# A hybrid attention, state-space and feed-forward layer: projections in one transfer, folds in a row, rounding of the down weights between attention outputs, and halved tiles at the last change of pass

**Profile.** The page is one execution under the profiler, slowest core; times in us unless marked ns, Lnnn a source line. Parts: engine busy times, 40 slices in busy tenths (PEclk is TensorE's granted clock), DMA queues, the critical chain, the costliest instruction groups (busy, mean ns, idle before and its releaser), DMA issues.

```text
span 125.6 us, 2089 instructions
## 1 busy us (share of the span) xinstructions
PE 116.5 (93%) x666; PEld 77.3 (62%) x666; DVE 94.4 (75%) x226; ACT 77.6 (62%) x147; POOL 86.8 (69%) x168
## 2 busy tenths in 40 slices
PE   5997999999999999999999999989999869999970
PEld 5885468658668758745769545567446457556640
DVE  0398999919865866949797899947899946784592
ACT  2145079695875468858865278865578764579800
POOL 2246469999999888888433578889978870038831
PEclk9999999999999999999999999999999999999999
DMA  3998940000000000000000000000000000000404
GB/s 90 297 277 322 354 135 8 0 0 0 0 0 0 5 5 0 0 0 0 0 0 5 0 0 0 0 3 5 0 0 0 3 0 0 5 0 24 143 0 167
DMA packets 5682, 5.80 MB, mean 46 GB/s; under 512 B 1140, under 2 KB 5160, under 8 KB 5672
## 3 DMA queue, kind: packets, MB, share of 16 engines
q1 hardware_dynamic: 4648, 5.52, 13.3%
q10 hardware_dynamic: 960, 0.15, 0.7%
q0 software_dynamic: 64, 0.02, 0.1%
HBM read 4.63 MB, written 1.05 MB: 45 GB/s over the span
## 4 chain that ended last, share of the span: by engine, by line
PE 66%; DVE 11%; POOL 10%; ACT 4%; issue 3%; DMA 3%; SPq 0%; POOLq 0%; DVEq 0%; ACTq 0%
PE psum L1195 22%; PE psum L1211 10%; PE psum L1134 7%; PE psum L1109 7%; PE psum L1074 6%; POOL rstd L296 4%; DMA qkv_sb<-in_qkv 3%; PE psum L1067 3%; DVE stats L696 3%; PE psum L1156 2%; PE psum L1122 2%; POOL f_tail L451 2%; ACT h_rows L559 2%; ACT normed L529 2%; PE psum L1050 2%
## 5 line engine op out<-in xcount | busy, mean ns | idle before, releaser
L607 ACT ACTIVATE gated<-psum,scales 128x512 f32<-128x512 f32 x24 | 16.3, 681 | 13.1 <-PE psum L1195 13.1
L451 POOL TENSOR_TENSOR f_tail<-fused,f_head 128x512 f16<-128x512 f32 x12 | 14.1, 1173 | 12.8 <-ACT f_head L613 12.5
L1211 PE MATMUL psum<-down,f_head 128*128 128x256 bf16 x96 | 22.1, 273 | 0.5 <-POOL f_tail L451 0.5
L1211 PE MATMUL psum<-down,f_tail 128*128 128x256 bf16 x96 | 22.0, 272 | 0.0
L958 DVE SCALAR_TENSOR_TENSOR fused<-psum,up_scales_fit,gated 128x512 f32<-128x512 f32 (+1 forms) x25 | 17.8, 716 | 4.6 <-PE psum L1195 3.3
L613 ACT ACTIVATE f_head<-fused 128x512 f16<-128x512 f32 (+1 forms) x25 | 15.1, 606 | 3.4 <-DVE fused L958 3.2
L966 DVE TENSOR_TENSOR f_tail<-fused,f_head 128x512 f16<-128x512 f32 (+1 forms) x13 | 9.7, 749 | 9.2 <-ACT f_head L613 9.1
L1195 PE MATMUL psum<-h_head,up 128*128 128x512 f16 x48 | 14.3, 379 | 0.0
L1195 PE MATMUL psum<-h_tail,up 128*128 128x512 f16 x48 | 14.3, 379 | 0.0
L1195 PE MATMUL psum<-h_tail,gate 128*128 128x512 f16 x48 | 14.3, 379 | 0.0
L1195 PE MATMUL psum<-h_head,gate 128*128 128x512 f16 x48 | 14.3, 379 | 0.0
(11 more groups left out here) (167 smaller groups left out, 257.2 us busy)
## 6 DMA issues: line engine op xcount, KB each, us to landing
x_in<-in_x SPq DMA_DIRECT2D x4, 256.0 KB, 4.2
qkv_sb<-in_qkv SPq DMA_DIRECT2D x3, 256.0 KB, 4.0
gate_raw<-in_gate_w SPq DMA_DIRECT2D x1, 768.0 KB, 6.8
up_raw<-in_up_w SPq DMA_DIRECT2D x1, 768.0 KB, 8.6
down_raw<-in_down_w SPq DMA_DIRECT2D x1, 768.0 KB, 10.3
out<-x_in SPq DMA_DIRECT2D x3, 256.0 KB, 2.1
wo_sb<-in_o_proj SPq DMA_DIRECT2D x1, 256.0 KB, 5.3
down_scale_all<-in_down_scale SPq DMA_DIRECT2D x1, 128.0 KB, 10.1
```

The costliest lines, as they stand in the source:

```text
L451: pool.tensor_tensor(f_tail[:, m, :], fused[:, m % FUSED, :], f_head[:, m, :], ALU.subtract).then_inc(f_tail_by_pool, 1)
L607: act.activation(gated[:, m % 2, :], psum[:, BANK_GATE[m % 2], :], ACT.Silu, scale=gate_scales[:, m:m + 1]).then_inc(gated_ready, 1)
L1211: last = pe.matmul(down_columns(n, t), part[:, m, t * P:t * P + P], down16[:, m, :], start=(m == 0 and (t % 2 == 0 or n == 2 * B - 1) and ...
```

**Starting point.**

| | us |
|---|---|
| time, median of 3 (range) | 127.56 (127.39 to 127.65) |
| the profiled execution: time, span of its trace | 127.35, 125.6 |
| busy in the span: TensorE, VectorE, ScalarE, GpSimd | 116.5, 94.4, 77.6, 86.8 |
| first projection transfer landed, first turning | 4.93, 4.98 |
| second half of a mask of exponents of down (grid end, VectorE at 24.17) | 1.23 |
| lifting of down in two halves (VectorE at 28.41 and 29.87), first lowering (30.86) | 0.95, 0.95, 1.00 |
| last down products end, last addition ends (chain) | 120.30, 123.32 |

**Computes.**

```python
x = L0_attn_a_x                                   # 2 x 512 x 256, float32
x = x + attn(layernorm(x), qkv, o_proj, gamma, beta)   # normalises again, causal softmax, adds its input
x = x + ffn(layernorm(x))
x = x + s4d(layernorm(x))                         # convolution along the first axis, of length 2
x = x + ffn(layernorm(x))
# ffn: gate = silu((x @ fp8(gate_w)) * gate_scale); up = (x @ fp8(up_w)) * up_scale
#      (gate * up) @ fp8(down_w) * down_scale          256 -> 768 -> 256
```

**Change tried.** The three parts of qkv arrive in one transfer, o_proj comes ahead of the second half of x, and the parameter rows come over ScalarE's queue. The turnings of q, k and v follow each other, then both folds; the first g is made in two halves with v, scores and z in between. VectorE's rounding of the down weights goes in between attention outputs 2 and 6. Copies of h go by halves of the rows instead of by halves of the columns. In pass 1 GpSimd makes two f_tails instead of three, in pass 2 it waits for x3 before two of them; the first lagged product goes to VectorE. At the last change two gate and up tiles are made by halves of rows. The marking of too large weights is added to the means instead of the down scales.

```diff
-WARM_UP = 14
-WARM_BETWEEN = 8
+WARM_UP = 17
-        POOL_TAILS = [(1, 3, 4), (1, 2, 4), (1, 2, 4), (1, 3, 4)]
+        POOL_TAILS = [(1, 3, 4), (1, 4), (1, 2, 4), (1, 3, 4)]
...
             load_x(0)
-            load_chunks(qkv_sb[:, :, 0:KEY], qkv[:, 0:KEY], q_loaded)
+            load_chunks(qkv_sb[:], qkv, qkv_loaded)
             load_x(1)
-            load_chunks(qkv_sb[:, :, KEY:2 * KEY], qkv[:, KEY:2 * KEY], k_loaded)
-            load_rows(param_rows, (gamma, beta, log_dt, d_param), params_loaded)
-            load_chunks(qkv_sb[:, :, 2 * KEY:], qkv[:, 2 * KEY:], v_loaded)
+            load_chunks(wo_sb[:], o_proj, wo_loaded)
             load_x(2)
             load_x(3)
-            load_chunks(wo_sb[:], o_proj, wo_loaded)
...
# GpSimd
+                    if n == 2:
+                        pool.wait_ge(x3_ready, first + 2)
                     tail(n, POOL_TAILS[n][0])
                     inverse_std(3, first, 2, negative_mean=True)
-                    tail(n, POOL_TAILS[n][1])
+                    if n == 2:
+                        pool.wait_ge(x3_ready, first + 4)
+                        tail(n, 2)
...
# ScalarE
-                    copy_h(n)
+                    copy_h(n, 1)
...
                 head(n, 4)
+                if n < 3:
+                    copy_h(n + 1, 0)
...
# VectorE
-            grid_begin(1)
-            xn_chunk(1)
-            grid_end(1)
-            grid_begin(2)
-            v_half(0)
-            row_max(0)
-            grid_end(2)
-            row_max(1)
-            lift_down(0)
-            g_chunk(1)
-            lift_down(1)
-            lower_down(0)
-            v_half(1)
+            row_max(0)
+            row_max(1)
+            g_second_half()
+            xn_second()
+            v_half(0)
+            grid_begin(1)
+            grid_end(1)
+            grid_begin(2)
+            g_chunk()
+            v_half(1)
             for k in range(2, K):
                 row_max(k)
...
                 attention_out(k - 2)
+                if k == 2:
+                    grid_end(2)
                 if k == 4:
+                    magnitude()
+                    lift_down(0)
+                if k == 5:
+                    lift_down(1)
+                    lower_down(0)
+                if k == 6:
                     lower_down(1)
-                    magnitude()
...
                 if n in (1, 2):
+                    x2_stats(first)
                     fuse(n, 0)
-                    x2_stats(first)
...
                     x3_stats(second)
+                    if n == 1:
+                        tail(n, 2)
                     fuse(n, 4)
                     tail(n, 3)
                     fuse(n, 5)
+                    if n == 1:
+                        first_lag_tap()
+                    h_tails(n + 1, 0)
                     tail(n, 5)
...
# TensorE
-            turn_w(0, q_loaded)
-            warm_up(WARM_BETWEEN)
-            turn_w(1, k_loaded)
+            turn_w(0)
+            turn_w(1)
+            turn_w(2)
...
+            turn_z_half(0)
             fold(BANK_WQK, 0, lambda kc: w_turned[:, 1, kc, :]).then_inc(wqk_made, 1)
-            turn_z(0, (2, 3))
-            turn_w(2, v_loaded)
-            make_g(0)
             fold(BANK_WVO, 2, lambda kc: wo_sb[:, kc, :]).then_inc(wvo_made, 1)
+            make_g_half(0)
+            turn_z_half(1)
+            make_v(0, (0, 1))
...
-            turn_z(1)
-            make_v(0)
             scores(0)
-            make_g(1)
-            scores(1)
+            scores(1)
+            make_g_half(1)
+            turn_z()
+            make_v(0, (2, 3))
+            make_g()
             turn_probs(0)
...
+            def gate_up_half(n, m, half):
+                cols = HALVES[half]
+                if half == 0:
+                    pe.wait_ge(gated_ready, (n - 1) * M + (m + 5))
+                    pe.wait_ge(fused_ready, (n - 1) * M + (m + 5))
+                for part, ready in ((h_head, h_head_ready), (h_tail, h_tail_ready)):
+                    pe.wait_ge(ready, 2 * n + (half + 1))
+                    for w, banks, made in ((gate16, BANK_GATE, gate_made), (up16, BANK_UP, up_made)):
+                        for c in range(C):
+                            last = pe.matmul(column(banks[m % 2], cols.start, S // 2), w[:, c, m * P:m * P + P],
+                                             part[:, c, cols], start=(part is h_head and c == 0),
+                                             stop=(part is h_tail and c == C - 1), skip_group_check=True)
+                        if half == 1 and part is h_tail:
+                            last.then_inc(made, 1)
...
+            HALVED = [(), (), (), (0, 1)]
...
                 turn_h(n + 1, 0)
                 down(n, M - 3)
+                for m in HALVED[n + 1]:
+                    gate_up_half(n + 1, m, 0)
                 turn_h(n + 1, 1)
                 down(n, M - 2)
                 down(n, M - 1)
```

More of the change, by code:

```diff
@@ L108, in hybrid_layer @@
         pos_half = sb("pos_half", [P, M])
-        param_rows = sb("param_rows", [4 * C, P])
-        params = sb("params", [P, 4 * C])
-        gammas, betas, log_dts, d_params = (params[:, C * n:C * n + C] for n in range(4))
+        param_rows = sb("param_rows", [3 * C, P])
+        params = sb("params", [P, 3 * C])
+        gammas, betas, d_params = (params[:, C * n:C * n + C] for n in range(3))
         scale_rows = sb("scale_rows", [2 * M, P])
@@ L184, in hybrid_layer, with tail_count @@
         tanh_in, tanh_out, trig_in, trig_out, magnitude_ready, taps_ready = sem("tanh_in"), sem("tanh_out"), sem("trig_in"), sem("trig_out"), sem("magnitude_ready"), sem("taps_ready")
-        POOL_TAILS = [(1, 3, 4), (1, 2, 4), (1, 2, 4), (1, 3, 4)]
+        POOL_TAILS = [(1, 3, 4), (1, 4), (1, 2, 4), (1, 3, 4)]
         DVE_TAILS = [tuple(m for m in range(M) if m not in tiles) for tiles in POOL_TAILS]
-        BANK_WT, BANK_WQK, BANK_WVO, BANK_PARAMS, BANK_SCALES, BANK_NORMS = [4, 5, 3], 2, 3, 7, 4, 5
+        def tail_count(tails, n, m):
+            return sum(len(tiles) for tiles in tails[:n]) + tails[n].index(m) + 1
+        BANK_WT, BANK_WQK, BANK_WVO, BANK_PARAMS, BANK_SCALES, BANK_NORMS = [4, 5, 3], 2, 4, 7, 4, 5
         BANK_Z = [[0, 1], [4, 5]]
-        BANK_G = [[6, 7], [0, 1]]
+        BANK_G = [[5, 2], [0, 1]]
         BANK_V = [[2, 3], [4, 5]]
@@ L250, in _ @@
             load_chunks(down_raw[:], down_w, w_loaded[2])
+            for n, array in ((2, c_re), (3, c_im)):
+                load_chunks(s4d_in[:, n, :].rearrange("p (c n) -> p c n", c=C), array, c_loaded)
             sp.dma_start(down_scale_all[:], down_scale.partition_broadcast(P)).then_inc(down_scale_loaded, 16)
@@ L471, in _ @@
                     inverse_std(2, first + 2, 2, negative_mean=True, with_std=True)
+                    if n == 2:
+                        pool.wait_ge(x3_ready, first + 2)
                     tail(n, POOL_TAILS[n][0])
                     inverse_std(3, first, 2, negative_mean=True)
-                    tail(n, POOL_TAILS[n][1])
+                    if n == 2:
+                        pool.wait_ge(x3_ready, first + 4)
+                        tail(n, 2)
                     inverse_std(3, first + 2, 2, negative_mean=True)
-                    tail(n, POOL_TAILS[n][2])
+                    tail(n, 4)
                     if n == 1:
-                        for t in range(T):
+                        for t in range(1, T):
                             lag_tap(t)
@@ L511, in v_part @@
                                ACT.Copy).then_inc(v_by_act, 1)
+            load_row(0, gamma)
+            load_row(1, beta)
+            load_row(2, d_param)
             act.dma_start(e_in[:, 0:HN].rearrange("p (c n) -> p c n", c=C),
@@ L519, in _ @@
             turned(0)
-            turned(1)
+            turned(2)
+            xn_half(0)
+            act.wait_ge(wqk_made, 1)
+            act.activation(wqk[:].rearrange("p c n -> p (c n)"), psum[:, BANK_WQK, :], ACT.Copy).then_inc(wqk_ready, 1)
+            act.wait_ge(wvo_made, 1)
+            act.activation(wvo[:].rearrange("p c n -> p (c n)"), psum[:, BANK_WVO, :], ACT.Copy).then_inc(wvo_ready, 1)
+            g_first_half()
             act.wait_ge(tanh_in, 1)
             act.activation(s4d[:, 3, :], s4d[:, 2, :], ACT.Tanh, scale=0.5).then_inc(tanh_out, 1)
[L523 to L526, removed]
+            xn_half(1)
             for k in range(T, K):
@@ L576, in copy_probs, with copy_h @@
                                ACT.Copy).then_inc(probs_cols_ready, 1)
[L578 to L581, removed]
+            def copy_h(n, half):
+                act.wait_ge(h_turned, 2 * n + half + 1)
+                act.activation(h_head[:, :, HALVES[half]], psum[:, BANK_H[half], :].rearrange("p (c s) -> p c s", c=C),
+                               ACT.Copy).then_inc(h_head_ready, 1)
             square_weights(0)
             exp_scores(0)
-            g_part(1)
+            exp_scores(1)
+            g_part()
```

(129 more changed lines are left out.)

97 lines of the change are left out of this document (53 added, 44 removed).

**Predicted.** TensorE was taken to bound the kernel, busy for 116.5 of 125.6 us. Sum: 127.56 - 1.0 (start) + 0.6 (attention) - 1.5 - 0.8 (passes) = 124.9 us, with 123.4 to 126.7 holding it 8 times in 10.

**Outcome.** The edit cost 0.76% of the run time.

| | before | after |
|---|---|---|
| time, median of 12 runs (range), us | 127.07 (126.95 to 127.65) | 127.98 (127.89 to 128.78) |
| profiled execution: time, span, us | 127.35, 125.6 | 127.92, 126.1 |
| busy in the span: TensorE, VectorE, ScalarE, GpSimd, us | 116.5, 94.4, 77.6, 86.8 | 115.6, 98.0, 77.2, 81.5 |

The ratio of the times is 1.0076, with a 95% interval of 1.0056 to 1.0095: the kernel is slower by 0.9 us. The time before was 127.56 us in three runs and 127.07 us in the twelve, so the prediction of 124.9 us meant 2.2 to 2.7 us less; 0.9 us more was measured. The two traces lie only 0.5 us apart, as the profiled execution of the kernel before took 127.35 us, 0.3 us more than its median.

The account below looks back on a forecast made before the run.

Parts of the forecast that it names:

- the start: Start of the kernel, projections in one transfer: expected 1.0 us less after a later landing and several gains.
- the last change of pass: Last switch between feed-forward passes: two tiles' first halves run inside TensorE's gap, winning about 1.5 us.
- the change before it: Preceding switch between feed-forward passes: one GpSimd tail fewer and copies by halves should win 0.8 us.
- new waits in attention: Attention: VectorE's down rounding moves between the row maxima; TensorE has other work queued, so 0.6 us is charged.
- its 1.23 us of before: Attention: duration listed for VectorE's grid end, the mask's second half, among the operations moved between the row maxima.
- the later landing: Start: 1.0 MB there near 6.0 to 6.7 us, where TensorE started at 4.98; costs 1.4 us.
- The filler's 1.27 us: Start: eight filler transposes on TensorE are gone, a gain of 1.27 us.
- the 0.7 us wait: Start: TensorE's 0.7 us before the g products is gone, now filled by the second fold.
- neighbours: Last switch between passes: TensorE's gap together with its neighbours was put at about 1.5 us, all to be won.
- The ending is unchanged: End of the kernel after the last pass: no change, no term in the sum.
- way to a slower kernel: Transfer lands at 8 us, last query tiles' maxima slip 2 + 2 us, passes return only 2.3: 128.5 us.

**Why the prediction was wrong.**

The prediction took 1.0 us off for the start, 1.5 for the last change of pass (between two passes of the feed-forward layers), 0.8 for the change before it, and charged 0.6 for new waits in attention: 124.9 us. Measured were 127.98 us against 127.07.

**The main cause: VectorE's rounding of the down weights ahead of the row maxima.** It is five operations: the second half of a mask, two lifts and two lowerings. The change puts them between the attention outputs. The prediction saw that they come ahead of the maxima, but sized the loss at 0.6 us, because TensorE had other work queued. This is the step that failed. The loss is 2.1 to 2.8 us, as much as the start wins or more. With these five operations cut to two columns the changed kernel took 125.86 us, 2.1 us less. With this one move made in the kernel before, it took 129.66 us instead of 127.06, 2.6 us more. Between the scores of the fourth query tile and the first gate product the kernel before needs 18.79 us and the kernel after 21.56, a loss of 2.8 us.

Two things were missed in that step. First, TensorE's order is fixed by its program: behind each late maximum stand an exponential, a copy and then TensorE's next product, and the work that TensorE had ahead of that product was shorter than the delay, so it stood 1.39, 0.66 and 0.65 us. Second, the mask's second half was priced at its 1.23 us of before, and took 2.00 us in its new place. There it started at 32.64 us, and GpSimd's piece at hand, of its own rounding of the up weights, ended at 33.81. Cut to two columns, the operation still took 1.17 us.

**The place alone does not decide it.** With the same rounding put ahead of the outputs, but in the changed order, the stretch from the fourth tile's scores to the first gate product took 21.90 us, no less than 21.56. The changed order puts VectorE's other work first: its first mask starts at 17.55 us instead of 15.44, while TensorE wants the maxima 2.1 us earlier. Together that is 4.2 us less room for the rounding. The earlier start is thus worth little as long as VectorE has the same work ahead of the maxima. That this is why the kernel before could afford the rounding is read from the two timelines; no run moved VectorE's start alone.

**The start** was right in direction and under-sized: 2.09 us were won at the scores of the fourth tile, not 1.0. The prediction charged 1.4 us for the later landing and named gains of 1.27, 0.7 and about 1 us, which comes to 1.6 us and not to 1.0. And the landing cost less: the single transfer was there by 5.69 us, earlier than the estimate of 6.0 to 6.7, so the first turning came 0.71 us later than before. With 0.71 in place of 1.4 its terms give 2.3 us. The filler's 1.27 us and the 0.7 us wait were gone as foreseen; a wait of 0.5 us for VectorE's copy of the turned weights was new.

**The last change of pass** was over-sized. Two tiles made by halves of rows were to win 1.5 us. With whole tiles put back, the stretch from the first gate product to the third tile of the last pass grew by 0.98 us, and that to the end by 0.4. The gap that the halves fill is the 0.95 us of waiting for normalised rows, and the "neighbours" that the prediction added to it were not won: the 0.5 us for a GpSimd f_tail stayed, where GpSimd's new wait for x3 (the rows after the convolution) holds that f_tail back for 0.36 us. The half products also had to wait for the first half's copy and subtraction, and then stood ahead of the second half's turning, which started at 105.05 us with its rows done at 103.93.

**The change before it** was to win 0.8 us and won nothing: the first gate product of pass 2 comes 34.91 us after that of pass 0, and before it was 34.95. The wait for rows is 0.79 us, and was 0.83. The term that failed is what the copies by halves bring. With one f_tail fewer GpSimd had the last shift of the normalisation done at 83.63 us against 83.81, which is 0.9 us earlier counted from the first gate product. But ScalarE's normalised rows, which began 0.04 us after the shift in the kernel before, began only at 84.50 us, since ScalarE had the copy of the first half ahead of them and that waited for TensorE's turning until 84.00. So one part of the change took back what another won, by the timelines; no run changed either alone.

**"The ending is unchanged" failed.** The mark for too large weights now goes to the means, and the returns of the mean on ScalarE, four additions and two f_tails on GpSimd wait for it. With the mark left out the kernel took 127.45 instead of 127.92 us in one execution, with a span of 125.6 instead of 126.1 us, and the stretch from the third tile of the last pass to the end was 16.4 instead of 17.0.

The spans add up so: -2.1 (start) + 2.8 (attention) - 0.7 (passes up to the third tile of the last) + 0.5 (ending) = +0.5 us. The prediction had -1.0, +0.6, -2.3 and 0. It was off by 2.2 us in attention, by 1.6 us in the passes and by 0.5 us in the ending, and the better start made up for 1.1 us of that.

The prediction's way to a slower kernel also named late maxima, at 2 us, but tied them to a transfer that lands at 8 us. The maxima slipped, and the transfer did not. Its sum of 128.5 us does not follow from the terms that it names: 127.56 + 2 + 2 - 2.3 is 129.3.

**What to carry to other kernels.**

When TensorE is made earlier, ask which engine feeds it next and whether that engine's queue has become earlier too. Work moved "in between" on an engine delays whatever chain hangs on its next operation; here 5.7 us of it cost 2.1 to 2.8 us. Price a moved operation by what the other engines do in its new place, not by its duration in the old one (2.00 against 1.23 us). A rarely needed mark or check, tied in with a wait, belongs where nothing that sets the end waits for it.

**What the runs showed of the hardware.**

- **Some VectorE operations wait for the GpSimd operation at hand.** A two-column mask operation took 1.17 us and ended at 34.29 us, with GpSimd's piece of 128x512 ending at 34.26; an addition on 128x8 took 1.01 us and ended at 112.67, with GpSimd's f_tail ending at 112.64. The profile shows the wait as a longer duration. The full mask took 1.91 and 2.00 us beside GpSimd pieces of 1.27 us or more, 1.09 us beside pieces four times shorter, and 0.96 us at 18.53 us, where GpSimd did nothing. So it is not a slowing in proportion but a wait for the operation at hand to end. The Trainium skill, page "SBUF — State Buffer", section "Who interferes with whom", says that with VectorE in a two-port mode whichever of the two engines issues first has a shared port pair for the whole instruction, and that the other fully blocks; this case's trace agrees for the mask, with 34.29 against 34.26 us. GpSimd pays too: its first piece behind the mask took 1.87 us where the others took 1.27.
- **Others do not wait.** The row maximum at 34.55 us took 0.68 us in the middle of a GpSimd piece, and 0.69 us at 45.48 us in the kernel with the narrow rounding, where GpSimd did next to nothing. And beside GpSimd's power on six columns, from 42.59 to 43.92 us in the kernel with the narrow rounding, a two-column lift and a two-column lowering took 0.13 and 0.16 us.
- **Short GpSimd operations are dear.** Twelve pieces of 128 columns took 5.02 us where three of 512 took 3.73 (both with VectorE's masks out of the way), and up to 7.17 us beside VectorE.
- **The landing of one large transfer scatters.** The first turning of the same 768 KB started between 5.69 and 6.61 us in six traces with the same load order, and the later marks move with it. In the trace with 6.33 us the twelve turnings then took 2.82 us instead of 1.54, though both traces show a granted clock of 1.00 there, the 2.4 GHz level; TensorE had been idle for 0.94 us before. In the trace with 6.61 us it had been idle for 1.34 us, and they took 1.53. What made them slow stays open.
